# Cross attention: segment maxima carried in the fourth block of the contraction instead of a product of their own

## What was changed

The fourth product (lo x lo) is given up, and its 16 rows of the contraction carry the maxima. In `cat` the blocks are now: for q hi, hi, marks, lo; for k hi, lo, marks, hi. The marks come from memory (`ident` has grown by 512 columns, `marks` takes the place of `shift`) and are zero for q; for k, row n of a head's block is one where the context row belongs to segment n mod 2 and n div 2 is that head's number in its quarter. In scores the q block is zero, so it adds nothing. After the max, one transpose of `mx` (128 x n, with the eight maxima at columns 32 to 39 of 40 in even quarters and 96 to 103 of 104 in odd ones, zeros elsewhere) puts the maxima on just the partitions on which `catT` has that block; ScalarE copies the 8 rows there for each of the four heads' columns, and the exp product adds them by itself. The segment product and three of the four transposes go. The copy of the maxima no longer waits for an earlier exp product, GpSimd's two subtractions of 512 columns become a 16-bit copy of 512 and two subtractions of 256, and its two memsets at the start become one of VectorE. The orders of the steps are the same.

```diff
-        idn2 = sb("idn2", [P, 4 * P], F16)
+        idn2 = sb("idn2", [P, 3 * P], F16)
...
+        mx = sb("mx", [P, 2, P], F16)
...
-        idn, seg, tri, ones = (idn2[:, n * P:(n + 1) * P] for n in range(4))
+        idn, tri, ones = (idn2[:, n * P:(n + 1) * P] for n in range(3))
...
-        cat = halves(CR, 1024).rearrange("p (h a b d) -> p h a b d", a=2, b=2, d=XD)
+        cat = halves(CR, 1024).rearrange("p (h n d) -> p h n d", n=4, d=XD)
...
-        shift = halves(CR + 4384, 256)
+        marks = halves(CR + 4384, 256)
...
+        def mx_at(q):
+
+            return 32 + 64 * (q % 2)
...
-            sp.dma_start(idn2[:, :], ident).then_inc(sem("idn_in"), 16)
+            sp.dma_start(idn2[:, :], ident[:, 0:3 * P]).then_inc(sem("idn_in"), 16)
...
+            sp.wait_ge(sem("idn_in"), 16)
+            sp.dma_start(marks, ident[:, 3 * P:7 * P]).then_inc(sem("idn_in"), 16)
...
             def x2_maxima(i, q):
                 pe.wait_ge(sem("xa_mn"), i * NQ + q + 1)
-                for h in range(QH):
-                    last = nc.tensor.transpose(bank16(xs_bank(i, q))[0:2, h * P:(h + 1) * P],
-                                               (a_mn2 if other(i, q) else a_mn)[:, h, :], idn)
-                last.then_inc(sem("xa_mTp"), 1)
+                n = mx_at(q) + 2 * QH
+                nc.tensor.transpose(bank16(xs_bank(i, q))[0:n, 0:P], mx[:, q % 2, 0:n], idn).then_inc(sem("xa_mTp"), 1)
 
             def x2_exp(i, q):
 
                 pe.wait_ge(sem("xa_mT"), i * NQ + q + 1)
-                mm(bank(xs_bank(i, q)), seg, shift2 if other(i, q) else shift, start=True, stop=False, skip_group_check=True)
                 r = slice(64 * (q % 2), 64 * (q % 2) + 64)
                 for h in range(QH):
                     pair = 4 * (q // 2) + h
                     last = mm(bank(xs_bank(i, q))[:, h * P:(h + 1) * P], catT[r, 1, pair, :], catT[r, 0, pair, :],
-                              start=False, stop=h == QH - 1, skip_group_check=True)
+                              start=True, stop=True, skip_group_check=True)
...
             def x1_hi(i, j):
                 act.wait_ge(sem("xa_n"), i + 1)
                 act.wait_ge(*seen("xa_catp", i))
-                A(cat[:, 0:16, 0, :, :], qk_(i)[:, 0:16, :].unsqueeze(2).broadcast_to([P, 16, 2, XD]), ACT.Copy)
-                A(cat[:, 16:32, :, 0, :], qk_(i)[:, 16:32, :].unsqueeze(2).broadcast_to([P, 16, 2, XD]),
+                A(cat[:, 0:16, 0:2, :], qk_(i)[:, 0:16, :].unsqueeze(2).broadcast_to([P, 16, 2, XD]), ACT.Copy)
+                A(cat[:, 16:32, 0:4:3, :], qk_(i)[:, 16:32, :].unsqueeze(2).broadcast_to([P, 16, 2, XD]),
                   ACT.Copy).then_inc(sem("xa_hi"), 1)
...
             def x2_maxima(i, q):
                 act.wait_ge(*seen("xa_mTp", i * NQ + q + 1))
-                act.wait_ge(*seen("xa_sT", used(i, i * NQ + q)))
-                A((shift2 if other(i, q) else shift)[0:2, :], bank16(xs_bank(i, q))[0:2, 0:512], ACT.Copy).then_inc(sem("xa_mT"), 1)
+                r = slice(mx_at(q), mx_at(q) + 2 * QH)
+                A(catT[r, 0, 4 * (q // 2):4 * (q // 2) + 4, :],
+                  bank16(xs_bank(i, q))[r, 0:P].unsqueeze(1).broadcast_to([2 * QH, 4, P]), ACT.Copy).then_inc(sem("xa_mT"), 1)
...
-                if i == 0:
-                    nc.gpsimd.memset(shift, 0.0)
-                    nc.gpsimd.memset(shift2, 0.0)
...
                 pool.wait_ge(sem("xa_hi"), i + 1)
-                TT(cat[:, 0:16, 1, :, :], qk_(i)[:, 0:16, :].unsqueeze(2).broadcast_to([P, 16, 2, XD]),
-                   cat[:, 0:16, 0, :, :], ALU.subtract)
-                TT(cat[:, 16:32, :, 1, :], qk_(i)[:, 16:32, :].unsqueeze(2).broadcast_to([P, 16, 2, XD]),
-                   cat[:, 16:32, :, 0, :], ALU.subtract).then_inc(sem("xa_lo"), 1)
+                if i == 0:
+                    pool.wait_ge(sem("idn_in"), 32)
+                nc.gpsimd.tensor_copy(cat[:, :, 2, :], marks.rearrange("p (h d) -> p h d", d=XD))
+                TT(cat[:, 0:16, 3, :], qk_(i)[:, 0:16, :], cat[:, 0:16, 0, :], ALU.subtract)
+                TT(cat[:, 16:32, 1, :], qk_(i)[:, 16:32, :], cat[:, 16:32, 0, :], ALU.subtract).then_inc(sem("xa_lo"), 1)
...
                 dve.wait_ge(sem("xa_s"), n + 1)
-                dve.wait_ge(*seen("xa_mTp", used(i, n)))
+                dve.wait_ge(*seen("xa_mTp", max(0, n - 1)))
+                maxima = mx[:, q % 2, mx_at(q):mx_at(q) + 2 * QH].rearrange("p (h s) -> p h s", s=2)
                 for s, k in SEGS:
-                    last = V.tensor_reduce((a_mn2 if other(i, q) else a_mn)[:, :, s], sc[:, :, k], AX.X, ALU.max, negate=True)
+                    last = V.tensor_reduce(maxima[:, :, s], sc[:, :, k], AX.X, ALU.max, negate=True)
...
+            V.memset(mx[:, :, :], 0.0)
...
+    marks = ident[:, 5 * P:].reshape(P, XH, XD)
+    for h in range(XH):
+        n = 2 * (h // 2 % QH)
+        marks[:MAIN, h, n] = 1
+        marks[MAIN:, h, n + 1] = 1
```

More of the change, by code:

```diff
@@ L258, in build @@
         a_r = sm[:, 224:232].rearrange("p (h s) -> p h s", s=2)
-        a_mn = sm[:, 240:244].bitcast(F16).rearrange("p (h s) -> p h s", s=2)
         ln_ps = sm[:, 244:245]
@@ L328, in build @@
         xpT2 = halves(ATT + 3584, 512).rearrange("p (l h q) -> p l h q", l=2, h=QH)
-        shift2 = halves(ATT + 3072, 256)
-        a_mn2 = sm[:, 280:284].bitcast(F16).rearrange("p (h s) -> p h s", s=2)
+        def mx_at(q):
+            return 32 + 64 * (q % 2)
         def ln_rows(c):
@@ L2256 @@
     pad = pad.reshape(-1, RW // 2)
-    ident = np.zeros((P, 4 * P), np.float16)
-    ident[:, 2 * P:3 * P] = np.triu(np.ones((P, P)), 1)
-    ident[:, 3 * P:] = 1
+    ident = np.zeros((P, 7 * P), np.float16)
     ident[:, :P] = np.eye(P)
-    ident[0, P:P + MAIN] = 1
-    ident[1, P + MAIN:2 * P] = 1
+    ident[:, P:2 * P] = np.triu(np.ones((P, P)), 1)
+    ident[:, 2 * P:3 * P] = 1
+    marks = ident[:, 5 * P:].reshape(P, XH, XD)
[3 more added lines that the diff above has]
+        marks[MAIN:, h, n + 1] = 1
     arrays = {
```

## The program it belongs to

```python
q = _ln((x @ Wq + bq).reshape(b, s1, H, HD), qn_w, qn_b)
k = _ln(kv[..., :HD], kn_w, kn_b)                 # 112 main rows
k_dca = _ln(kv_dca[:, :, 0], kn_dca_w, kn_dca_b)  # 16 further rows
ctx = _attn(qT, k..., v...)          # softmax over the 112
ctx_dca = _attn(qT, k_dca..., v_dca...)  # softmax over the 16
ctx = ctx + DCA_WEIGHT * ctx_dca
```

## Where the time went without the edit

| | us |
|---|---|
| median of 3 runs | 1035.87 (1030.80, 1035.87, 1036.84) |
| the profiled execution | 1033.32 |
| its span, first to last instruction | 1031.5 |
| busy: PE, DVE, ACT, POOL | 909.6, 794.4, 632.5, 530.3 |

### Profiler output for the unedited kernel

One profiled execution on the slowest core, in us unless ns is written; L12 is line 12 of the kernel. 1 busy time (PEld: TensorE's weight loads), 2 busy tenths in 40 slices (PEclk: granted clock), 3 DMA queues, 4 the chain that ended last, 5 costly groups with the idle time before them and its releaser, 6 DMA issues. The chain is left out here.

```text
span 1031.5 us, 24251 instructions
## 1 busy us (share of the span) xinstructions
PE 909.6 (88%) x8457; PEld 639.6 (62%) x8457; DVE 794.4 (77%) x1866; ACT 632.5 (61%) x1571; POOL 530.3 (51%) x602
## 2 busy tenths in 40 slices
PE   3577789999999999999999999999997699999950
PEld 1244456777776676767676777767764378787730
DVE  5688877878788988888898776778666677777666
ACT  3577768777877877778777766666641044444420
POOL 5788863546456464776653354203454334444542
PEclk9576679999999999999999999999998799999995
DMA  5322410101000011121001124032234344444274
GB/s 172 90 75 70 155 42 22 30 22 50 17 22 17 22 50 37 47 67 64 18 14 29 56 81 144 21 91 67 82 117 139 114 133 144 141 143 140 80 285 150
DMA packets 47686, 84.02 MB, mean 81 GB/s; under 512 B 6433, under 2 KB 36385, under 8 KB 47521
## 3 DMA queue, kind: packets, MB, share of 16 engines
q1 hardware_dynamic: 39648, 61.50, 19.1%
q0 software_dynamic: 6912, 19.93, 5.3%
q10 hardware_dynamic: 1008, 1.03, 0.3%
HBM read 52.82 MB, written 31.98 MB: 82 GB/s over the span
## 5 line engine op out<-in xcount | busy, mean ns | idle before, releaser
L659 PE MATMUL ps<-whi,ar 128*128 128x256 f16 (+1 forms) x880 | 248.6, 283 | 15.4 <-DVE ar L1763 9.1
L661 PE MATMUL ps<-whi,ar 128*128 128x256 f16 (+1 forms) x880 | 248.2, 282 | 0.0
L660 PE MATMUL ps<-wlo,ar 128*128 128x256 f16 (+1 forms) x880 | 248.2, 282 | 0.0
L1541 POOL TENSOR_TENSOR ar<-ar,sm 128x512 f32<-128x512 f32 x64 | 69.9, 1092 | 159.5 <-DVE sm L1829 159.5
L1592 POOL DMA_INDIRECT y<-ar,idx x80 | 76.8, 960 | 100.3 <-ACT ar L1419 85.0
L1448 POOL TENSOR_TENSOR sm<-sm,mhalf 128x1 f32<-128x1 f32 (+2 forms) x72 | 125.2, 1739 | 6.0
L659 PE MATMUL ps<-ar 128*128 128x128 f16 (+1 forms) x768 | 117.3, 206 | 7.3 <-DVE ar L1713 5.5
L660 PE MATMUL ps<-ar 128*128 128x128 f16 (+1 forms) x768 | 116.9, 206 | 0.0
L661 PE MATMUL ps<-ar 128*128 128x128 f16 (+1 forms) x768 | 116.9, 206 | 0.0
L659 PEld LDWEIGHTS ps<-whi,ar 128*128 128x128 f16 x880 | 86.5, 98 | 41.4 <-DVE ar L1763 9.8
L659 PE MATMUL ps<-ar,whi 128*128 128x512 f16 x292 | 111.2, 381 | 0.1
(11 more groups left out here) (233 smaller groups left out, 2287.0 us busy)
## 6 DMA issues: line engine op xcount, KB each, us to landing
ar<-xg SPq DMA_DIRECT2D x80, 144.0 KB
ar<-in_wall SPq DMA_DIRECT2D x16, 512.0 KB, 3.7
stg<-in_wall SPq DMA_DIRECT2D x32, 188.0 KB, 2.5
ar<-in_wall SPq DMA_DIRECT2D x8, 608.0 KB, 4.2
whi<-y SPq DMA_DIRECT2D x4, 1024.0 KB, 8.0
wlo<-y SPq DMA_DIRECT2D x4, 1024.0 KB, 17.5
xg<-in_pad SPq DMA_DIRECT2D x1, 2304.0 KB
xg<-x1d SPq DMA_DIRECT2D x4, 512.0 KB, 3.9
```

What stands on the lines that cost most here:

```text
L659: mm(o, l_hi, r_hi, start=start, stop=False, skip_group_check=True)
L660: mm(o, l_hi, r_lo, start=False, stop=False, skip_group_check=True)
L661: return mm(o, l_lo, r_hi, start=False, stop=stop, skip_group_check=True)
L1541: TT(pr, pr, eq4.unsqueeze(2).broadcast_to([P, GB, S]), ALU.mult).then_inc(sem("p_n"), 1)
```

## Timing with the edit

Faster: a run takes 1.5% less time than it did.

| | before | after |
|---|---|---|
| median of 4 runs each, us | 1035.36 (1030.80 to 1036.84) | 1017.74 (1017.01 to 1022.88) |
| ratio after / before | | 0.9851, 95% interval 0.9826 to 0.9876 |
| profiled execution, its span, us | 1033.32, 1031.5 | 1017.26, 1015.4 |
| busy PE, DVE, ACT, POOL, us | 909.6, 794.4, 632.5, 530.3 | 876.7, 796.8, 638.3, 525.6 |

A forecast was written before the change was run, and what follows sets the result against it. TensorE was taken as the bound from 182 to 600 us, and a ring of waiting engines from 36 to 150 us. 1033.3 - 18 - 8 = 1007.3, stated as 1008 us; forecast alone 996 to 1016, range 994 to 1023.

The forecast's parts named there:

- rival A: Even quarters' 40-column transposes pay the gaps: 4.0 us less gain from 182 to 600 us, total 1013; chance 0.25.
- B: VectorE becomes the bound: 7 us gained from 182 to 600 us and 4 before, total 1022; chance 0.15.
- The sign that was named for "right": Stage from 182 us shorter by 16 to 23 us, TensorE's waits there growing from 8.7 to some 14 us.
- a ring: From 36 to 150 us no engine is full; the engines wait for each other, TensorE busy 88.5 of 114 us.
- The product and the transposes at 2.4 GHz: TensorE per quarter, 182 to 600 us: maxima save 0.365 us, exp 0.21; 0.575 times 40 quarters is 23.0 us.
- I take no gap: Even quarters' single 40-column transpose assumed without gaps, like the f32 128*48 rows; otherwise 20 x 0.20 = 4.0 us lost.
- What is given back: Of 23 us saved from 182 to 600 us, 5 go to TensorE idling (ends 0 and 7), leaving -18.
- VectorE's load: VectorE's unchanged 348 us would fill 88% of the shortened 395 us stage, making TensorE idle more.
- a third of 25: Before 182 us, 24 quarters save 1.05 us each of TensorE's time, 25 at most; a third counted, -8 us.
- ScalarE's 14.0 us of waits for L758: From 36 to 150 us ScalarE waited in 16 pieces for the exp product; upper end 16 x 1.05 = 17 us.
- Rival D: Less TensorE activity makes its clock rise later in the first stage: +21 us, total 1054; chance 0.05.
- The edits priced at nothing: ScalarE's copy, VectorE's reductions, memsets and extra DMA about 0; GpSimd 2.09 against 2.30 us per batch, in the noise.

The follow-up runs named there:

- seg_late: Changed kernel with a 512-column segment product, result overwritten, back ahead of the exp in quarters of batches 5 to 15; 1024.26 us, ratio 0.9911 to before.
- n128: Changed kernel with the one transpose of the maxima taking 128 columns in all quarters, added columns zero; 1014.97 us, ratio 0.9826 to before.
- n128_later: n128 with TensorE's transposes of q for the next batch (L711) one step later in the order; 1011.98 us, ratio 0.9793 to before.
- after_again: The changed kernel run again without edits, as base for others of its group; 1020.94 us, ratio 0.9867 to before.
- seg_early: Changed kernel with a 512-column segment product, result overwritten, back ahead of the exp in quarters of batches 0 to 4; 1022.46 us, ratio 0.9896 to before.
- n128_warm: n128 with six 512-column products with zeros in places where TensorE idles 1.6 to 1.8 us for VectorE; 1012.51 us, ratio 0.9783 to before.
- tr_early: Changed kernel with the transpose of the maxima issued four times in quarters of batches 0 to 4, three results unused; 1019.79 us, ratio 0.9874 to before.
- both_early: Changed kernel with the edits of seg_early and tr_early together; 1021.79 us, ratio 0.9900 to before.
- n128_once: n128 with GpSimd's copy of the marks left out for batches 1 to 6; 1012.74 us, ratio 0.9789 to before.
- three: n128 with the fillers of n128_warm and the marks copied once as in n128_once; 1011.99 us, ratio 0.9781 to before.
- all_four: The kernel of three with the later transposes of q of n128_later as well; 1008.77 us, ratio 0.9764 to before.
- before_warm: The kernel before the change with the fillers of n128_warm in the same idle places; 1031.28 us, ratio 0.9984 to before.

## Afterwards

### Why the prediction was right, and where its size was off

The direction held, and the gain comes from where it was forecast, mostly TensorE's shorter stream in the steady stage. The size was off: 26 us against the profiled time were forecast, and 16.1 came. The result, 1017.7 us, lies above the forecast's own 996 to 1016; the stated range holds it because it also took in rivals A and B. The sign that was named for "right", a steady stage shorter by 16 to 23 us, did not come: it was 11.3. TensorE's waits there did grow about as forecast (12.6 us for "some 14").

**What bounds the kernel.** Right for the plain periods of the steady stage: there seg_late passes on 0.67 of each 0.86 us, and 62% over the whole of it. For the first stage "a ring" held better than its price.

**The product and the transposes at 2.4 GHz.** The odd quarter is as priced: maxima 0.42 to 0.07 us. The exp likewise: L754's 0.31 us are gone, of which 0.09 is still there as the gap into the 64-row tile.

**"I take no gap" for the 40-column transpose.** This step failed, and rival A is what happened here (its own sum, 1013, was still 5 us too low). The row it leaned on, 128*48 in f32, was nearer in columns, but not in kind; the 128*2 row, f16 like the new one, had the right 0.20 us. Why the f32 row has no gap, no run here shows. Over 11 steady batches that is 22 x 0.20 = 4.4 us, and n128 took 0.33 us per period of it back. The Trainium skill, TensorEngine Tiling (Array Packing), says under Key Properties that a change of the tiling mode drains the engine, and under Performance Considerations puts a stationary operand of up to 64 columns in narrower tiles. The f16 products of this trace agree with both: 0.09 us in and 0.10 out at 40 columns, none at 104, and none at 128 in n128's.

**What is given back.** Forecast were 5 us. In the plain periods 0.5 us of 1.9 went, and n128_later, which won 0.39 of it back, shows where for the most part: the transposes of the next q, which share a bank with the context and so wait for VectorE. TensorE's idle between batches 4 and 15 grew by 4.2 us in all. The forecast had named VectorE's load, not this wait; its size was about right.

**First stage: "a third of 25".** Mis-sized: 8 us forecast. The two traces of after show 4.2 and 4.5 us at batch 4, seg_late's, with the same first stage, 5.6; adding the segment product back cost 1.5 to 3 us, the transposes nothing, both 3 to 5. The clock granted from 36 to 150 us ranged from 0.54 to 0.73 in the fourteen traces, so about 3 us at this point stay uncertain, and which part of the change gave the gain stays open. ScalarE's 14.0 us of waits for L758 were the end of a ring, not a path: they went (after has 2.3 us from 36 to 182) and the time did not follow.

**Not in the forecast: the clock.** Rival D put a later rise of the clock in the first stage. That was not it: after_again had more of the upper level there than before (0.72 against 0.64), the first trace of after a little less (0.61), and both gained the same. What came was short drops to the lower level in the steady stage, behind idle places that before had as well. In the profiled run it was one, at 385 us. Between batches 9 and 10 that run gained nothing (10.7 to 10.6 us), where seg_early, without a drop in that place, gained 1.4 (10.2 to 11.6): so one drop costs 1.5 us, and 1.4 by n128 beside n128_warm.

**The sum again** for the profiled run: 4.2 at batch 4; then 41 quarters x 0.575 = 23.6, less 4.0 for 20 gaps, 4.2 for the idle that TensorE gained, 1.4 for the drop = 14.0; measured 11.3. The 2.7 us that stay open are spread: 0.15 us in each plain period, 0.3 to 0.5 in four of the others. From batch 10 to 11 the gain grew by only 0.6 and from 12 to 13 by 0.9, where a plain period brings 1.4. VectorE is busy 34.6 of 39.7 and 39.0 of 42.8 us there, against 31.5 of 38.9 in a plain period, which makes it the likely cause; that was not tried by itself.

**The edits priced at nothing.** ScalarE's copy takes 588 ns, as forecast, and GpSimd's step 1.99 us for 2.09. The memsets and the additional load were not tried by themselves; nothing in the sum asks for them.

### What to carry to other kernels

Price a small product by the distance to its neighbours and look at its tile form as much as at its columns: a padded 128-column transpose was cheaper than one of 40. Work taken from the engine that is the bound comes back only as far as the next wait in its own queue, so look in the order for the step that was just in time before. Where TensorE becomes a little emptier, look at the granted clock behind its idle places, and compare it over the stages before reading a difference of a few us off two single traces.

### What had not been expected of the hardware

The granted clock of TensorE fell to the lower level for a few microseconds behind idle stretches of 1.6 to 2.2 us, though it had been busy nearly all the time before. Of the traces between 182 and 700 us, all eight of kernels with the lighter stream and unfilled idle places show at least one drop (after, after_again, n128, seg_early, tr_early, both_early, n128_later, n128_once), in varying places; the two of the heavier stream (before, seg_late) none with the same idle, though these are two traces only; the four with fillers (n128_warm, three, all_four, before_warm), whose idles there are under 0.9 us, none. The number of drops differs from run to run: two traces of one program, with one and with four of them, differ by 4.7 us in their spans. Why one idle of 1.57 us brings a drop and the next does not, the runs do not show.
